# A two-layer graph network: product and norm of a node tile in one period, one normalised array between the layers

## The diff under test

- `norm_step` is gone: its steps stand in `dense_step`, so tile t-1 has its products and its norm in period t. The last period of a layer falls away.
- TensorE makes the eight products of a tile in steps 0, 1, 3 and 4, two in a step. They stood one to a step, in steps 6 to 9 and 12 to 15.
- The norm's intermediate arrays (hb, hg, ha, u) are written back to the PSUM bank of the product.
- Layer 0 stores one array z1: the residual, normalised, with no gamma and beta. Layer 1 gathers from it. Gamma is multiplied into layer 1's weights once, between the layers, and beta's part is made by 8 products into `bconst`. The residual in layer 1 is z1 times a factor kept for each node in `nodes`.
- In layer 0 the transposed own rows come from a transposed copy of x, `xcol`, by DMA, and not by TensorE and ScalarE. In layer 1 own rows are transposed in steps 5 and 7 of the period before.
- The first window is loaded with no wait for the start indices (it is at edge 0), and the first 15 gathers stand ahead of the test of the flag, 4 of them ahead of the gather of `drow`.
- The four whole chunks are 2, 7, 9, 12 (before: 1, 5, 9, 13).

Cut to its core; removed lines of the engines' steps stand in the code above and are left out:

```diff
 KC = D // 128
-WHOLE = (1, 5, 9, 13, TAIL)
+WHOLE = (2, 7, 9, 12, TAIL)
...
-HOT_AT = (13, 1, 5, 9)
-KEY_AT = 12
+HOT_AT = (15, 2, 7, 10)
+KEY_AT = 13
+EARLY = 4
...
+C_CNT, C_RCP, C_AGG, C_AGGT, C_AGGC = 0, 1, 1, 1, 2
+C_OWN, C_MEAN = (0, 1), (3, 4)
+C_OWNT, C_OWNC = 5, 7
+C_XR2, C_HB, C_DEV0, C_HG, C_HA, C_U, C_DEV1, C_SHIFT, C_Z, C_KEEP = 4, 6, 7, 8, 9, 11, 12, 13, 14, 14
...
-    period(0, 0, 0, -1, True, False, False)
-    period(1, 1, 0, 0, True, True, False)
+    period(0, 0, 0, -1, True, False)
+    period(1, 1, 0, 0, True, True)
     with eng.Fori(1, NT // 2) as i:
-        period(2 * i, 0, i, i - 1, True, True, True)
-        period(2 * i + 1, 1, i, i, True, True, True)
-    period(NT, 0, NT // 2, NT // 2 - 1, False, True, True)
-    period(NT + 1, 1, NT // 2, NT // 2, False, False, True)
+        period(2 * i, 0, i, i - 1, True, True)
+        period(2 * i + 1, 1, i, i, True, True)
+    period(NT, 0, NT // 2, NT // 2 - 1, False, True)
...
+            window(0, 0, 0)
+            sp.dma_start(dall[:, 0:ER], dst.rearrange("(p e) -> p e", p=125)).then_inc(s_dall, 16)
+            sp.dma_start(cst[:, :], consts).then_inc(s_const, 16)
...
-            load_window(0, 0, 0)
             load_window(1, 1, 0)
...
-                    hold(sp, s_xt, t + L * T - 1, s_tick)
+                    if L == 0:
+                        hold(sp, s_h, t - 1, s_tick)
+                        sp.dma_start(xT[:, k, :, 0:PN], xcol[bass.ds(t, 1), :, :, :].rearrange("t p q m -> p (t q) m")).then_inc(s_xc[k], 16)
...
+                    hold(sp, s_z, t + L * T + 1, s_tick)
+                    sp.dma_start((z1 if L == 0 else out)[bass.ds(t * PN, PN), :], zo[0:PN, k, :]).then_inc(s_st[k], 16)
                 if L == 1:
...
+            def gather(L, t, c):
+                column = t * CH + c
+                pool.indirect_dma_start(rows[:, c, :], None, table[L],
+                                        bass.IndirectOffsetOnAxis(ap=wsrc[:, column:column + 1], axis=0),
+                                        engine_sem=s_desc if c < MAIN else None).then_inc(s_row[c], 16)
+            for c in range(EARLY):
+                gather(0, 0, c)
             hold(pool, s_rowi, 1, s_tick)
             pool.indirect_dma_start(drow[:, :], None, dst.rearrange("(p e) -> p e", p=125),
                                     bass.IndirectOffsetOnAxis(ap=rowi[:, 0:1], axis=0)).then_inc(s_drow, 16)
+            for c in range(EARLY, MAIN - 1):
+                gather(0, 0, c)
             hold(pool, s_flag, 1, s_tick)
             flag = pool.value_load(flagi[0:1, 0:1], min_val=0, max_val=1)
             for L in range(2):
...
                         if c == MAIN - 1:
                             wait(pool, s_used, n * MAIN)
                             with pool.If(tail):
...
+                def own_step(t, k, j, c):
                     if c == C_OWNT:
...
+                        pe.wait_ge(s_xs[k], 16 * (NT // 2) + 16 * (j + 1))
+                        pe.wait_ge(s_aT, t + T)
                         for q in range(KC):
                             m = pe.transpose(psX[:, q, 0:PN], xs[0:PN, k, q * 128:(q + 1) * 128], ident[0:PN, 0:PN])
                         m.then_inc(s_xt, 1)
...
+                def dense_step(t, k, j, c):
+                    n = t + L * T
+                    if c in C_OWN:
+                        if c == C_OWN[0]:
+                            pe.wait_ge(s_w[L], 16)
+                            wait(pe, s_z, n - 1)
+                            if L == 0:
+                                pe.wait_ge(s_xc[k], 16 * (j + 1))
+                            else:
+                                pe.wait_ge(s_fold, 2 * KC)
+                                pe.wait_ge(s_xT, t + 1)
+                        for q in range(2):
+                            product(n, k, xT, 0, 2 * C_OWN.index(c) + q)
+                    if c == C_AGGT:
                         pe.wait_ge(s_agg, n + 1)
...
+                        if L == 0:
+                            wait(pe, s_aT, n)
+                        else:
+                            pe.wait_ge(s_xT, t + 1)
                         for q in range(KC):
                             m = pe.transpose(psX[:, q, 0:PN], agg[0:PN, k, q * 128:(q + 1) * 128], ident[0:PN, 0:PN])
                         m.then_inc(s_at, 1)
...
+                    if c in C_MEAN:
+                        if c == C_MEAN[0]:
                             pe.wait_ge(s_aT, n + 1)
...
+                        for q in range(2):
+                            product(n, k, aT, 1, 2 * C_MEAN.index(c) + q)
+                if L == 1:
+                    pe.wait_ge(s_w[1], 16)
+                    pe.wait_ge(s_cols, 16)
+                    pe.wait_ge(s_cnt, NT)
+                    for b in range(2):
+                        for q in range(KC):
+                            m = pe.matmul(psC[0:PN, b, :], col[:, 1, q:q + 1].to_broadcast([128, PN]), w[:, 1, 1 - b, q, :],
+                                          start=(q == 0), stop=(q == KC - 1))
+                    m.then_inc(s_fix, 1)
...
+                        act.wait_ge(s_xt, t + 1)
+                        act.activation(xT[:, k, :, 0:PN], psX[:, :, 0:PN], ACT.Copy).then_inc(s_xT, 1)
+                def deviation(n, k, b):
+                    act.wait_ge(s_nmean[b], n + 1)
+                    act.activation(squares[0:PN, :], psH[0:PN, k, :], ACT.Square, bias=nmean[0:PN, b:b + 1],
+                                   accum_out=spread[0:PN, b:b + 1]).then_inc(s_spread[b], 1)
+                    act.wait_ge(s_spread[b], n + 1)
+                def dense_step(t, k, j, c):
                     n = t + L * T
...
+                    if c == C_AGG:
                         act.wait_ge(s_used, MAIN * (n + 1))
                         act.wait_ge(s_rc, n + 1)
                         act.activation(agg[0:PN, k, :], psA[0:PN, k, :], ACT.Copy,
...
+                                       scale=node[0:PN, k, 0:1]).then_inc(s_agg, 1)
+                    if c == C_AGGC:
                         act.wait_ge(s_at, n + 1)
                         act.activation(aT[:, k, :, 0:PN], psX[:, :, 0:PN], ACT.Copy).then_inc(s_aT, 1)
...
+                    if c == C_XR2 and L == 1:
+                        act.wait_ge(s_xs[k], 16 * (NT // 2) + 16 * (j + 1))
+                        wait(act, s_u, n - 1)
+                        act.activation(xr2[0:PN, k, :], xs[0:PN, k, :], ACT.Copy,
+                                       scale=node[0:PN, k, 2:3]).then_inc(s_xr2, 1)
                     if c == C_DEV0 and L == 0:
...
+                        deviation(n, k, 0)
+                        act.activation(sd0[0:PN, :], spread[0:PN, 0:1], ACT.Sqrt, bias=eps, scale=1.0 / D).then_inc(s_sd[0], 1)
                     if c == C_DEV1:
...
+                        deviation(n, k, 1)
+                        if L == 0:
+                            act.activation(sd1[0:PN, 0:1], spread[0:PN, 1:2], ACT.Sqrt, bias=eps2,
+                                           scale=(1.0 + EPS) / D).then_inc(s_sd[1], 1)
+                            act.activation(sd1[0:PN, 1:2], spread[0:PN, 1:2], ACT.Sqrt, bias=eps,
+                                           scale=1.0 / D).then_inc(s_sd[1], 1)
+                        else:
+                            act.activation(sd1[0:PN, 0:1], spread[0:PN, 1:2], ACT.Sqrt, bias=eps,
+                                           scale=1.0 / D).then_inc(s_sd[1], 2)
+                    if c == C_Z:
                         act.wait_ge(s_shift, n + 1)
...
+                        wait(act, s_st[k], 16 * (j + L * (NT // 2)))
+                        act.activation(zo[0:PN, k, :], psH[0:PN, k, :], ACT.Identity, bias=shift[0:PN, :],
+                                       scale=rstd1[0:PN, 0:1]).then_inc(s_z, 1)
+                if L == 1:
+                    act.wait_ge(s_fix, 1)
+                    for b in range(2):
+                        for q in range(KC):
+                            act.activation(w[:, 1, b, q, :], w[:, 1, b, q, :], ACT.Copy,
+                                           scale=col[:, 0, q:q + 1]).then_inc(s_fold, 1)
+                def period(t, k, j, jp, chunks, dense):
                     for c in range(MAIN):
                         if chunks and c in SPLIT:
                             split(t, k, c)
+                        if chunks and L == 1:
+                            own_step(t, k, c)
                         if dense:
...
                     n = t + L * T
...
+                    held = psH[0:PN, k, :]
+                    if c == C_CNT:
                         wait(v, s_agg, n - 1)
...
                         if L == 0:
+                            wait(v, s_nodes, n - 1)
                             v.wait_ge(s_used, MAIN * (n + 1))
                             v.tensor_scalar(cntm[0:PN, k:k + 1], psC[0:PN, k, 0:1], 1.0, None, ALU.max).then_inc(s_cnt, 1)
```

(103 more changed lines are left out.)

196 lines of the change are left out of this document (52 added, 144 removed).

## What the kernel has to compute

```python
def _layernorm(x, axis=-1, eps=1e-05):
    m = jnp.mean(x, axis=axis, keepdims=True)
    v = jnp.var(x, axis=axis, keepdims=True)
    return (x - m) / jnp.sqrt(v + eps)
...
# layer 0
agg = segment_sum(x[s], d) / maximum(cnt, 1)
h = x @ w_self.T + agg @ w_neigh.T + bias
hn = (h - mu) * rsqrt(var + LN_EPS) * gamma + beta
x = _layernorm(x + relu(hn))
# layer 1, node_feature is x
h = _layer_norm(node_feature, gamma, beta)
mean = segment_sum(h[src], dst) / maximum(cnt, 1)
out = mean @ W_l.T + b_l + h @ W_r.T
x = _layernorm(x + (relu(out) + node_feature))
```

## The kernel as it stood

| | before |
|---|---|
| time, median of 3 executions (lowest, highest) | 2179.37 us (2176.57, 2179.79) |
| the profiled execution: its time; its span | 2180.98 us; 2179.1 us |
| PE busy, instructions | 1913.8 us (88%), 6448 |
| DVE busy, instructions | 1422.1 us (65%), 2996 |
| ACT busy, instructions | 1158.2 us (53%), 2202 |
| POOL busy, instructions | 1597.8 us (73%), 1632 |
| PE busy in 80 to 1030 us, 1180 to 2110 us | 881.83 of 950 us, 826.15 of 930 us |
| DVE busy in the same stretches | 708.07 us, 560.34 us |
| DMA: moved, mean rate | 508.68 MB, 233 GB/s |
| granted TensorE clock, mean | 0.986 |
| chain that ended last | POOL 24%, DMA 23%, PE 15%, issue 14%, DVE 12%, ACT 10% |

### One profiled run, no edit

How to read it: one execution, slowest core, us unless ns; L and a number is a source line. 1 busy time by engine, 2 the same in 40 slices (tenths; PEclk the granted TensorE clock), 3 DMA queues, 4 the chain that set the end, 5 groups by cost and what they waited for, 6 DMA issues and landing times.

```text
span 2179.1 us, 31513 instructions
## 1 busy us (share of the span) xinstructions
PE 1913.8 (88%) x6448; PEld 1037.5 (48%) x6449; DVE 1422.1 (65%) x2996; ACT 1158.2 (53%) x2202; POOL 1597.8 (73%) x1632
## 2 busy tenths in 40 slices
PE   3999999999999999898948898898988988988887
PEld 1555555555555555555514444444444444444443
DVE  4677777777777777777646565566565665665654
ACT  1555555555555555555525555555555555555544
POOL 4777777777777777777547777777777777777773
PEclk8999999999999999999979999999999999999999
DMA  5877777777788777777647877877777778778774
GB/s 195 263 235 242 235 245 244 237 238 232 240 245 235 243 231 245 240 235 235 205 146 223 248 239 238 249 235 244 242 236 243 241 241 248 239 241 247 240 241 135
DMA packets 199177, 508.68 MB, mean 233 GB/s; under 512 B 57521, under 2 KB 57521, under 8 KB 198762
## 3 DMA queue, kind: packets, MB, share of 16 engines
q0 software_dynamic: 129360, 424.14, 63.8%
q1 hardware_dynamic: 69786, 84.25, 12.6%
HBM read 469.86 MB, written 38.40 MB: 233 GB/s over the span
## 4 chain that ended last, share of the span: by engine, by line
POOL 24%; DMA 23%; PE 15%; issue 14%; DVE 12%; ACT 10%; POOLq 1%; ACTq 0%; DVEq 0%; SPq 0%
POOL rows L372 24%; DMA rows<-x,wsrc 12%; DVE low L706 10%; DMA rows<-h,wsrc 10%; ACT high L522 9%; PE psH L469 6%; PE psA L460 3%; PE psA L464 3%; PE psA L461 2%; POOLq L385 1%; DVE ha L751 1%; PE psA L446 1%; DMA xr<-x 1%; ACT squares L544 0%; PE psC L449 0%
## 5 line engine op out<-in xcount | busy, mean ns | idle before, releaser
L706 DVE TENSOR_TENSOR low<-rows,high 128x512 fp32r<-128x512 f32 x1200 | 828.8, 692 | 697.8 <-ACT high L522 689.6
L522 ACT ACTIVATE high<-rows 128x512 fp32r<-128x512 f32 x1200 | 754.9, 630 | 966.8 <-DMA rows<-h,wsrc 476.4
L372 POOL DMA_INDIRECT rows<-x,wsrc x808 | 806.6, 998 | 259.4 <-issue 187.8
L372 POOL DMA_INDIRECT rows<-h,wsrc x808 | 788.9, 976 | 283.0 <-issue 164.5
L460 PE MATMUL psA<-high,hot 128*125 128x512 f32 x1200 | 656.6, 547 | 126.9 <-DVE low L706 107.9
L461 PE MATMUL psA<-low,hot 128*125 128x512 f32 x1200 | 478.4, 399 | 0.0
L460 PEld LDWEIGHTS psA<-high,hot 128*125 128x125 f32 x1200 | 225.4, 188 | 450.5 <-DVE low L706 254.6
L464 PE MATMUL psA<-rows,hot 128*125 128x512 f32 x800 | 428.8, 618 | 0.0
L469 PE MATMUL psH<-w,aT 128*125 128x512 f32 x800 | 409.5, 595 | 0.0
L469 PE MATMUL psH<-w,xT 128*125 128x512 f32 x800 | 408.2, 592 | 1.5 <-issue 1.5
L449 PE MATMUL psC<-ones,hot 128*125 128x2 f32 x800 | 307.5, 384 | 82.3 <-DVE low L706 80.4
(11 more groups left out here) (83 smaller groups left out, 863.6 us busy)
## 6 DMA issues: line engine op xcount, KB each, us to landing
rows<-x,wsrc POOLq DMA_INDIRECT x808, 5.5
rows<-h,wsrc POOLq DMA_INDIRECT x808, 6.1
xs<-x SPq DMA_DIRECT2D x50, 250.0 KB
x<-x1o SPq DMA_DIRECT2D x50, 250.0 KB
h<-h1o SPq DMA_DIRECT2D x50, 250.0 KB
xs<-h SPq DMA_DIRECT2D x50, 250.0 KB
xr<-x SPq DMA_DIRECT2D x50, 250.0 KB
out<-x1o SPq DMA_DIRECT2D x50, 250.0 KB
```

Source lines behind the costliest of these rows:

```text
L372: pool.indirect_dma_start(rows[:, c, :], None, table[L], bass.IndirectOffsetOnAxis(ap=wsrc[:, column:column + 1], axis=0), engine_sem=s_de ...
L522: act.activation(high[:, i % PARTS, :], rows[:, c, :], ACT.Copy).then_inc(s_high, 1)
L706: v.tensor_tensor(low[:, i % PARTS, :], rows[:, c, :], high[:, i % PARTS, :].bitcast(F32), ALU.subtract).then_inc(s_low, 1)
```

## Forecast, written ahead of the run

A per-tile loop of TensorE's products and VectorE's norm and splits was to set the pace, 24.3 us in layer 0 and 21.3 in layer 1. 2179 + 165 + 20 - 26 gave about 2335 us, range 2170 to 2410.

## On the chip

The edit cost 36.5% of the run time.

The changed kernel takes 2969.64 us (median of 4 executions, 2965.74 to 2982.74), the kernel before 2178.68 us (median of 4, 2176.57 to 2179.79). The ratio is 1.3646 with a 95% interval of 1.361 to 1.3682: slower by 791 us.

A forecast was written before the change was run, and what follows sets the result against it.

The forecast's parts named there:

- a loop through TensorE's early products and VectorE's later splits: Each tile: products in steps 0 to 4, norm at step 6 ahead of later splits; 24.3 us in layer 0, 21.3 in layer 1.
- VectorE's part: Bias add to square root, splits, norm work and store, some behind ScalarE's splits: 13.5 us in layer 0, 10.7 in layer 1.
- the term of 10.6 us for TensorE's part: Eight products at 0.86 us, four split visits at 0.58, a whole one about 1.0, transposes 0.4: 10.6 us a tile.
- Gains forecast at the ends, 26 us: 15 gathers ahead of the flag, about 15 us, and a norm period less at both ends, 4 and 7 us.
- The other side: VectorE and TensorE overlap better, gathers at 1.25 us still set the pace: near 2125 us; faster was given 0.22.

## Afterwards

### Why the prediction was right in direction and wrong in size

**What slowed the kernel.** The main cause is the place of the steps. The change put a tile's mean, transposes, products and norm into one period of 16 steps, the mean and the products in its first five. ScalarE and VectorE meet these results in program order, in front of the splits that TensorE needs next, so the engines wait for one another in turn. With the norm one period after its products, and the mean's chain (count, mean, transposes, copy) and the products back in their former steps, the rest of the change kept, the kernel took 2266.7 us: 703 of the 791 us were the schedule's. The normalised array, the norm in PSUM, the folded weights and the transposed copy of x are all in that kernel, and the gathers of its layer 0 start 19.5 us earlier and end where they ended before, at 1076 us.

**Right: slower, because a loop through TensorE's early products and VectorE's later splits passes the pace of the gathers.** The forecast added two parts to one loop for each tile. TensorE's goes from the split of the tile's first chunk to the last product, VectorE's from the bias add behind that product to the first split of the next tile. VectorE's part in layer 0 was forecast at 13.5 us; it measured 13.4 us (819.62 to 833.0). In layer 1 it was 11.5 us against 10.7. The forecast's sums have slips that don't matter here: the terms of 13.5 add up to 13.8, 10.6 and 13.5 to 24.1 and not 24.3, and a tile has one window of gathers, not two (1051.6 us for 50 tiles were 21.0 us each).

**Wrong: the size, 2335 us forecast and 2969.6 measured, outside 2170 to 2410.** The step that failed is the term of 10.6 us for TensorE's part, taken as the sum of its matmuls in steps 0 to 4. From the first split to the bias add it measured 17.0 us in layer 0 (833.0 to 849.98) and 15.5 us in layer 1 (2313.1 to 2328.56). The tile came to 30.4 and 26.9 us where 24.3 and 21.3 were forecast; 6.1 and 5.6 us on 50 tiles each are 585 of the 635 us missing. The gathers of layer 0 took 457 us longer than before where 165 were forecast, those of layer 1 337 us where it was 20. What the sum left out:

- TensorE's matmuls with the last chunk of the tile before, and the test for a 17th chunk that stands in front of them, behind the wait for the last split: 2.3 us without a matmul in the median tile of layer 0, 2.6 us in layer 1. The kernel before has the same test in the same step, but its register load took 302 ns there and 1500 ns here (medians). Moving only this test from step 15 to step 12, where the load took 303 ns again, took 335 us off, 3.35 us a tile.
- ScalarE's waits for TensorE at the mean and at the copy of the transposed mean, in steps 1 and 2. The forecast counted only the norm's waits. With the copy alone one step later the kernel took 2880.0 us, 90 less. With the norm alone a period later it took 2826.4 us, only 143 less, because the loop through the copy is nearly as long: 27.6 us in layer 0. In layer 1 the norm's place took nothing off (1387.5 us of gathers against 1371.3).
- The granted clock. After the gap at the end of a tile of layer 0 it stood at 0.50 of full speed for 2.60 us, then at 0.73 for 6.10 us, while TensorE made the first products; the first two took 3.4 us and not 1.7. An estimate from these stretches: 2.60 x 0.50 + 6.10 x 0.27 = 2.9 us of lost clock in a tile. The clock followed the waits: with the test moved its mean rose from 0.867 to 0.948 with nothing done for it. Three more products per tile that nothing reads, put into TensorE's waits on top of that, raised it to 0.965 and gained nothing measurable in the whole (2629.7 against 2634.5 us), but they add work of their own, so what the clock alone is worth stays open.

**Gains forecast at the ends, 26 us, did not show.** The 15 early gathers put the first at 4.7 us, where it was at 24.2 us; but with the former schedule restored layer 0's last gather started at 1076.1 us, before at 1075.8. A period less at the ends saved nothing either: from the last gather of layer 0 to the first of layer 1 it is 51.7 us in the changed kernel, 38.3 before.

**The other side, 2125 us if gathers still set the pace, did not come,** for the reason above: only 20 us of ScalarE's waits in layer 0 were for gathered rows, 452 before.

**What stays open.** The last 4% of the kernel with the former schedule, 69 us of it in layer 1. Its trace has 77.3 us there in which TensorE waits for a tile's own rows, which that arrangement loads late; and TensorE's register loads for that test in layer 1 take 98.5 us where they took 15.1 us before. No run took either away. With the four products of own rows bunched in steps 0 and 1 as well, the first wait fell to 7.0 us and the kernel took 2341.8 us, so layer 1 can be slow without it. Why the same load takes 0.3 us in one arrangement and 1.5 us or more in another is open too. How the 703 us divide among the waits can't be said by adding single runs: they lie on the same loops.

### What to carry to other kernels

Before two pipeline stages are put into one period, write down for each in-order engine what it will stand waiting for, and what behind that wait another engine needs to make it come; the sum once around each such circle, not the busy share, is the least time of a period. Count all of them, not only the one through the step that moved: cutting one of two loops of nearly equal length gains little (143 of 791 us here). Costs that were small or hidden (a test in front of a matmul, a clock that falls in a gap) count in full once they lie on such a loop, and the duration they had in the old arrangement need not hold in the new one.

### What the hardware showed that was not expected

A test by a register value on TensorE's queue can cost far more than its branch, and how much depends on where it stands. From the end of VectorE's split to the first matmul behind the test it was 2.3 us in the median tile of layer 0 and 2.6 us in layer 1, against 0.05 and 0.3 us with the test moved three steps ahead. Most of it is the register load: 302 ns in the median of the kernel before (at most 321), 1500 ns in the changed kernel (at most 2743), 303 ns with the test moved. No run tells why. The branch of the changed kernel:

```profile
L441 PEldq COMPARE_BRANCH  x100: 75/207/343, 39.7 to 2958.9; - x100
```

The Trainium skill, "Advanced Engine Details and Errata", section Control Flow Timing, gives about 108 ns for a compare-and-branch; the trace has 207 ns in the median, and the measurement decides. The Trainium skill, "Runtime: NRT & Kernel Launch", section Instruction fetch mechanics, says that a taken branch to a target outside the fetched window holds execution until a fetch is done; in one tile of layer 0 the trace leaves no room for that: the load starts at 801.20 us and takes 2.16 us, the branch ends at 803.92 us, and the next matmul starts at 803.97.
